# Attention and layer norm in a chain of five stages: turns placed next to scores and value products, bias on VectorE, layer norm as a pipeline

## What was changed

In TensorE's program a slot's `extra(..., 0)` now comes before the first turn (except in slot 7), and the second turn before `extra(..., 1)`. The bias of the feed-forward norm moves from ScalarE to VectorE. In slot 7 the denominator of the first half is computed before the mask is laid for the second half. The layer norm phase is unrolled over the sequences, with two buffers for each intermediate (four for the centred values) and two banks for each product, in an order in which several sequences are under way at a time.

```diff
--- before.py
+++ after.py
@@ -1120,16 +1120,18 @@
                     scored = prev if h < 3 else cur
                     if cur:
                         project(it, h)
+                    if h < SLOTS - 1:
+                        extra(it, h, 0, cur, prev, prev2)
                     if turned:
                         turn(it, h - 4, 0)
-                    extra(it, h, 0, cur, prev, prev2)
+                    if h == SLOTS - 1:
+                        extra(it, h, 0, cur, prev, prev2)
                     if scored:
                         scores(it, h - 3, 0)
                     if turned:
                         mix(it, h - 4, 0)
+                        turn(it, h - 4, 1)
                     extra(it, h, 1, cur, prev, prev2)
-                    if turned:
-                        turn(it, h - 4, 1)
                     if h == 7 and prev:
                         gate_up(it - 1, 2, it, cur)
                     if cur:
@@ -1209,10 +1211,6 @@
                 act.activation(rstd[:, :], bank_f[:, :], ACT.Ln, bias=const["eps"][:, 0:1]).then_inc(lv_ready.sem, 1)
                 act.wait_ge(lv_ready.sem, lv_ready.at(ft, 1))
                 act.activation(rstd[:, :], rstd[:, :], ACT.Exp, scale=-0.5).then_inc(rstd_ready.sem, 1)
-
-            def add_bias(ft):
-                act.wait_ge(xh_ready.sem, xh_ready.at(ft, 1))
-                act.activation(xn[:, :], xn[:, :], ACT.Identity, bias=chan[:, 1:2]).then_inc(xn_ready.sem, 1)
 
             def gelu(ft, i):
                 r = slice(0, HR[i])
@@ -1260,8 +1258,6 @@
                         exponential(it, h - 3, 1)
                     if 2 in v:
                         copy_values(it, v[2])
-                    if h == 6 and prev:
-                        add_bias(it - 1)
 
             act.preload_act_table_set(EXP_LN_SET)
             act.wait_ge(zeroed.sem, 5)
@@ -1336,6 +1332,10 @@
                 ve.wait_ge(rstd_ready.sem, rstd_ready.at(ft, 1))
                 ve.scalar_tensor_tensor(out=xn[:, :], in0=cen[:, :], scalar=chan[:, 0:1], in1=rstd[:, :],
                                         op0=ALU.mult, op1=ALU.mult).then_inc(xh_ready.sem, 1)
+
+            def add_bias(ft):
+                ve.wait_ge(xh_ready.sem, xh_ready.at(ft, 1))
+                ve.tensor_scalar(xn[:, :], xn[:, :], chan[:, 1:2], None, ALU.add).then_inc(xn_ready.sem, 1)
 
             def gated(ft, i):
                 r = slice(0, HR[i])
@@ -1372,16 +1372,17 @@
                         if h < 7:
                             denominator(it, h - 3, 0)
                         center(it, h - 3, 1)
+                        if h == 7:
+                            denominator(it, h - 3, 0)
                         if cur or h < 2:
                             lay_mask(it, h - 2, 1)
-                        if h == 7:
-                            denominator(it, h - 3, 0)
                     if prev2 and h == 0:
                         gated(it - 2, 2)
                     if prev and h == 4:
                         residual(it - 1, (it + SEQS - 1) % SEQS)
                     if prev and h == 6:
                         scale_normed(it - 1)
+                        add_bias(it - 1)
 
             ve.memset(xs[HD:P, 0:1], 0.0)
             ve.memset(fs[HD:P, 0:1], 0.0).then_inc(zeroed.sem, 1)
@@ -1468,12 +1469,13 @@
 
     with ExitStack() as ctx:
         m = Memory(ctx, nc, prefix)
-        res = m.sb("res", [P, T])
-        cen = m.sb("cen", [P, T])
-        sq = m.sb("sq", [P, T])
-        lv = m.sb("lv", [P, T])
-        rstd = m.sb("rstd", [P, T])
-        bank = [m.bank(f"bank{i}") for i in range(2)]
+        res = m.sb("res", [P, 2, T])
+        cen = m.sb("cen", [P, 4, T])
+        sq = m.sb("sq", [P, 2, T])
+        lv = m.sb("lv", [P, 2, T])
+        rstd = m.sb("rstd", [P, 2, T])
+        bank_m = [m.bank(f"bank_m{i}") for i in range(2)]
+        bank_v = [m.bank(f"bank_v{i}") for i in range(2)]
         res_ready, mean_ready, cen_ready = m.counter("res_ready"), m.counter("mean_ready"), m.counter("cen_ready")
         sq_ready, var_ready, lv_ready = m.counter("sq_ready"), m.counter("var_ready"), m.counter("lv_ready")
         rstd_ready, x_written = m.counter("rstd_ready"), m.counter("x_written")
@@ -1481,35 +1483,81 @@
 
         @block.tensor
         def _(pe):
-            with pe.Fori(0, SEQS) as b:
+            def mean(b):
                 pe.wait_ge(res_ready.sem, b + 1)
-                pe.matmul(bank[0][:, :], const["mean"][:, :], res[:, :], start=True, stop=True).then_inc(mean_ready.sem, 1)
+                if b >= 2:
+                    pe.wait_ge(cen_ready.sem, b - 1)
+                pe.matmul(bank_m[b % 2][:, :], const["mean"][:, :], res[:, b % 2, :],
+                          start=True, stop=True).then_inc(mean_ready.sem, 1)
+
+            def variance(b):
                 pe.wait_ge(sq_ready.sem, b + 1)
-                pe.matmul(bank[1][:, :], const["mean"][:, :], sq[:, :], start=True, stop=True).then_inc(var_ready.sem, 1)
+                if b >= 2:
+                    pe.wait_ge(lv_ready.sem, b - 1)
+                pe.matmul(bank_v[b % 2][:, :], const["mean"][:, :], sq[:, b % 2, :],
+                          start=True, stop=True).then_inc(var_ready.sem, 1)
+
+            for k in range(SEQS + 1):
+                if k < SEQS:
+                    mean(k)
+                if k >= 1:
+                    variance(k - 1)
 
         @block.scalar
         def _(act):
-            with act.Fori(0, SEQS) as b:
-                act.preload_act_table_set(EXP_LN_SET)
+            def square(b):
                 act.wait_ge(cen_ready.sem, b + 1)
-                act.activation(sq[:, :], cen[:, :], ACT.Square).then_inc(sq_ready.sem, 1)
+                if b >= 2:
+                    act.wait_ge(var_ready.sem, b - 1)
+                act.activation(sq[:, b % 2, :], cen[:, b % 4, :], ACT.Square).then_inc(sq_ready.sem, 1)
+
+            def inverse_deviation(b):
                 act.wait_ge(var_ready.sem, b + 1)
-                act.activation(lv[:, :], bank[1][:, :], ACT.Ln, bias=const["eps"][:, 0:1]).then_inc(lv_ready.sem, 1)
+                if b >= 2:
+                    act.wait_ge(x_written.sem, b - 1)
+                act.activation(lv[:, b % 2, :], bank_v[b % 2][:, :], ACT.Ln, bias=const["eps"][:, 0:1])\
+                   .then_inc(lv_ready.sem, 1)
                 act.wait_ge(lv_ready.sem, b + 1)
-                act.activation(rstd[:, :], lv[:, :], ACT.Exp, scale=-0.5).then_inc(rstd_ready.sem, 1)
+                act.activation(rstd[:, b % 2, :], lv[:, b % 2, :], ACT.Exp, scale=-0.5).then_inc(rstd_ready.sem, 1)
+
+            act.preload_act_table_set(EXP_LN_SET)
+            for k in range(SEQS + 1):
+                if k < SEQS:
+                    square(k)
+                if k >= 1:
+                    inverse_deviation(k - 1)
 
         @block.vector
         def _(ve):
-            with ve.Fori(0, SEQS) as b:
-                x = xT[:, bass.ds(b * T, T)]
-                ve.tensor_tensor(res[:, :], x, x0T[:, bass.ds(b * T, T)], ALU.add).then_inc(res_ready.sem, 1)
+            def add(b):
+                if b >= 2:
+                    ve.wait_ge(cen_ready.sem, b - 1)
+                    ve.wait_ge(mean_ready.sem, b - 1)
+                x = xT[:, b * T:(b + 1) * T]
+                ve.tensor_tensor(res[:, b % 2, :], x, x0T[:, b * T:(b + 1) * T], ALU.add).then_inc(res_ready.sem, 1)
+
+            def center(b):
                 ve.wait_ge(res_ready.sem, b + 1)
                 ve.wait_ge(mean_ready.sem, b + 1)
-                ve.tensor_tensor(cen[:, :], res[:, :], bank[0][:, :], ALU.subtract).then_inc(cen_ready.sem, 1)
-                ve.wait_ge(cen_ready.sem, b + 1)
+                if b >= 4:
+                    ve.wait_ge(x_written.sem, b - 3)
+                ve.tensor_tensor(cen[:, b % 4, :], res[:, b % 2, :], bank_m[b % 2][:, :], ALU.subtract)\
+                  .then_inc(cen_ready.sem, 1)
+
+            def write_x(b):
                 ve.wait_ge(rstd_ready.sem, b + 1)
-                ve.tensor_tensor(x, cen[:, :], rstd[:, :], ALU.mult).then_inc(x_written.sem, 1)
-
+                ve.tensor_tensor(xT[:, b * T:(b + 1) * T], cen[:, b % 4, :], rstd[:, b % 2, :], ALU.mult)\
+                  .then_inc(x_written.sem, 1)
+
+            add(0)
+            add(1)
+            for k in range(SEQS + 2):
+                if k < SEQS:
+                    center(k)
+                if k + 2 < SEQS:
+                    add(k + 2)
+                if k >= 2:
+                    write_x(k - 2)
 
 
 def expert_phase(nc, prefix, xT, const, w, out):
```

## What the kernel has to compute

```python
def attn_layer(x, Wqkv, qs, ksc, Wo):          # 16 heads of 64, window 32
    q, k, v = split(x @ Wqkv)                  # into heads
    q, k = l2norm(q) * qs, l2norm(k) * ksc
    q = q * cos * scale + rotate_half(q) * sin * scale
    k = k * cos / scale + rotate_half(k) * sin / scale
    # each window of 32 queries looks at its own and the previous window
    attn = softmax(where(mask, -max, q @ k.T * 8), -1)
    return (attn @ v) @ Wo

def ffn_layer(x, g, bln, W1, b1, W2, b2):
    xn = (x - mu) / jnp.sqrt(var + 1e-05) * g + bln
    a, gate = jnp.split(xn @ W1 + b1, 2, -1)   # 341 channels each
    return a * gelu(gate) @ W2 + b2

for layer in range(6):
    x = attn_layer(shift_tokens(x), ...) + x
    x = ffn_layer(shift_tokens(x), ...) + x
x = layernorm(x + x0)                          # x0: the input of attention
```

## Baseline

| | |
|---|---|
| median of 3 runs | 5614.18 us (5612.95 to 5621.78) |
| profiled execution | 5614.01 us, span 5612.1 us |
| mean granted TensorE clock | 0.966 |
| busy TensorE / VectorE / ScalarE / GpSimd | 90% / 75% / 64% / 70% of the span |

### One profiled run, no edit

The page is one execution under the profiler, slowest core; times in us unless marked ns, Lnnn a source line. Parts: engine busy times, 40 slices in busy tenths (PEclk is TensorE's granted clock), DMA queues, the critical chain, the costliest instruction groups (busy, mean ns, idle before and its releaser), DMA issues. The chain is left out here.

```text
span 5612.1 us, 115070 instructions
## 1 busy us (share of the span) xinstructions
PE 5032.5 (90%) x35572; PEld 2620.9 (47%) x35572; DVE 4228.8 (75%) x7371; ACT 3587.7 (64%) x6073; POOL 3942.2 (70%) x3460
## 2 busy tenths in 40 slices
PE   6777699999999999999999999999999966777798
PEld 2323255555555555555555555555555522332243
DVE  5777577877787778777878787878787835777666
ACT  5666467677766776777667766776677645666333
POOL 5777677777777777777777777777777715877400
PEclk8999899999999999999999999999999978999899
DMA  0000233334333443334333443334333300000000
GB/s 25 1 1 0 64 97 98 96 99 111 99 96 95 109 105 96 95 98 112 101 95 97 109 106 95 97 97 114 99 97 97 99 18 11 1 1 0 19 6 9
DMA packets 288616, 401.74 MB, mean 72 GB/s; under 512 B 99673, under 2 KB 107341, under 8 KB 288021
## 3 DMA queue, kind: packets, MB, share of 16 engines
q1 hardware_dynamic: 288468, 400.27, 28.3%
HBM read 24.72 MB, written 2.10 MB: 5 GB/s over the span
## 5 line engine op out<-in xcount | busy, mean ns | idle before, releaser
L1436 POOL TENSOR_TENSOR at_qn<-at_t,at_rn 128x512 f32<-128x512 f32 x768 | 961.4, 1273 | 575.9 <-ACT at_rn L1171 410.4
L1179 ACT ACTIVATE at_pr<-at_sc 128x384 f32<-128x384 f32 x768 | 396.3, 516 | 660.7 <-DVE at_sc L1306 660.2
L1302 DVE TENSOR_REDUCE at_mx<-at_bank_s 128x4 f32<-128x384 f32 x768 | 424.9, 553 | 510.8 <-PE at_bank_s L1006 509.4
L1006 PEld LDWEIGHTS at_bank_s<-at_qk 64*64 64x64 f32 x12288 | 530.7, 133 | 581.0 <-issue 581.0
L645 POOL TENSOR_TENSOR s_hc<-s_h,s_csb 128x512 f32<-128x512 f32 x512 | 637.0, 1268 | 234.1 <-DVE s_h L549 208.0
L1443 POOL TENSOR_TENSOR at_pr<-at_pr,at_rden 128x384 f32<-128x384 f32 x768 | 634.9, 827 | 219.4 <-DVE at_rden L1325 218.8
L1006 PE MATMUL at_bank_s<-at_qk 64*64 64x96 f32 x12288 | 676.0, 249 | 0.0
L262 PE MATMUL s_bank_y<-s_hc,ident 128*128 128x512 f32 x1024 | 543.6, 658 | 56.7 <-DVE s_y L507 56.7
L1417 POOL TENSOR_TENSOR at_sq<-at_sq 128x512 f32<-128x512 f32 x384 | 487.4, 1269 | 96.0 <-ACT at_sq L1161 96.0
L1016 PEld LDWEIGHTS at_bank_t<-ident,at_pr 128*96 128x96 f32 x3072 | 346.1, 126 | 405.1 <-issue 383.4
L1320 DVE TENSOR_REDUCE at_den<-at_pr 128x4 f32<-128x384 f32 x768 | 422.1, 550 | 142.9 <-ACT at_pr L1179 134.9
(11 more groups left out here) (189 smaller groups left out, 9703.4 us busy)
## 6 DMA issues: line engine op xcount, KB each, us to landing
at_qk<-at_qn SPq DMA_DIRECT2D x1536, 128.0 KB, 2.4
at_vals<-at_vtok SPq DMA_DIRECT2D x384, 192.0 KB, 2.5
at_vals<-at_vtok SPq DMA_DIRECT2D x384, 128.0 KB, 2.5
at_vals<-at_vtok SPq DMA_DIRECT2D x288, 64.0 KB, 2.1
at_xs<-xT SPq DMA_DIRECT2D x48, 128.0 KB, 2.3
at_w_qk<-in_at_w_qkv SPq DMA_DIRECT2D x96, 64.0 KB, 2.1
at_fs<-xT SPq DMA_DIRECT2D x48, 128.0 KB, 2.2
at_xs<-xT SPq DMA_DIRECT2D x48, 127.8 KB, 2.4
```

What stands on the lines that cost most here:

```text
L1006: mm = pe.matmul(bank_s[f][rows, i * KB:(i + 1) * KB], qk[rows, r, u, 0, LOOK + c:LOOK + c + QB], qk[rows, r, u, 1, c:c + KB], start=False ...
L1436: pool.tensor_tensor(qn[:, j, half, :], t[:, j, 2 * half, :], rn[:, :], ALU.mult)\
```

## Timing with the edit

About level: a run takes 0.45% more time than it did.

The changed kernel takes 5639.66 us (median of 5 runs, 5635.3 to 5645.8) against 5612.95 us: a ratio of 1.0045 (95% interval 1.0031 to 1.0060). It is slower by about 27 us, and TensorE was granted more clock than before, not less (0.975 against 0.966).

The account below looks back on a forecast made before the run. The busiest engine was to bound the pipelined layer norm, TensorE attention. 5614 us less 40 (layer norm) plus 23 (attention) gave 5597 us, between 5560 and 5635; faster 0.56, the same 0.24, slower 0.20.

Parts of the forecast that it names:

- Both halves of the sum: Layer norm between the stages: about 40 us gained; attention: about 23 us lost.
- The layer norm saves about 40 us.: Layer norm between the stages, run as a pipeline: 23 to 33 us in place of 68 us.
- The 23 to 33 us for the phase: Layer norm as a pipeline: 7 us to fill, then seven periods of 2.2 to 3.7 us.
- The wait for the bias (0.9 us a pass) is hardly worth anything.: Attention, TensorE's bias wait: little gained, since VectorE's rotation and ScalarE's gelu come later in that slot and do not move.
- 0.5 us from the wait for the probabilities, 0.2 us from fewer switches.: Attention, per pass: 0.5 us won of a 0.75 us wait, perhaps 0.2 us from fewer tile-shape switches.
- The norm product waits 0.7 us in the two slots without a second extra product.: Attention: the later turn delays the sum of squares, so the norm product waits 0.7 us in these two slots.
- That is 1.2 us a pass lost.: Attention: 1.2 us a pass lost against 0.7 won, 48 times, about +23 us.
- it prolongs slot 7: Attention: the bias on VectorE prolongs slot 7 rather than hides it; no separate size given.
- The strongest counter-case, 5660 us: Attention: norm product delayed in every slot, 8 times 0.25 us a pass more, adding 60 to 90 us.

## Afterwards

### Why the prediction was wrong

The forecast was 5597 us, between 5560 and 5635, with a slight lean to faster; the measured time is 5639.7 us against 5613 us. Both halves of the sum had the right sign, a gain in the layer norm and a loss in attention, and the loss was three times as large as forecast (74 us in place of 23).

The main cause of the slowdown is the first turn of each slot (the transpose of four blocks of probabilities), moved behind the other product. With it put back alone the kernel takes 5532.3 us, 1.4% less than the kernel before, in place of 5639.7 us, 0.45% more. ScalarE runs in order, with the copy of the turned tile between its two squares; the later turn delays the second square, GpSimd's sum of squares and the norm product that needs it. With the second square moved ahead of the copy, and TensorE's late turn left alone, the kernel takes 5559.4 us and the two slots of a pass in which the norm product had waited are back at their old 9.29 and 8.24 us.

**"The layer norm saves about 40 us."** Right, and a little low: the layer norm alone gives 46 us (5616.7 to 5570.4). The 23 to 33 us for the phase came from a period of 2.2 to 3.7 us, with products of 2.07 us at the upper end; the phase took 16.7 us. In the pipeline TensorE is granted 0.97 of its clock, not 0.54, a product takes 1.02 us, and the period is 1.92 us, three vector steps. By an estimate from these rows, fifteen products that are 1.05 us shorter (the first one still had the upper clock) make 16 us of the gain; the prediction had no term for the clock.

**"The wait for the bias (0.9 us a pass) is hardly worth anything."** Right. With the turn back and the bias on VectorE, slot 7 takes 11.02 us as before; the wait moved to the gelu, 1.0 us a pass.

**"0.5 us from the wait for the probabilities, 0.2 us from fewer switches."** Right in size: 0.44 us in slot 0, where that wait is, and 0.24 us over four other slots. But the late first turn won neither, for both are there with the first turn put back. The wait shrinks from 31.8 to 5.1 us because the denominator is computed ahead of the mask and so 0.59 us earlier; the 0.24 us go with the second turn ahead of the other product, and that fewer switches of tile shape are the reason was not shown.

**"The norm product waits 0.7 us in the two slots without a second extra product."** The mechanism, the slots and nearly the size are right: the waits are 0.52 and 0.59 us, and the slots get 0.70 and 0.85 us longer.

**"That is 1.2 us a pass lost."** This is the step that failed. Two delays of 0.7 us are already 1.4; the sum booked 1.2, with no working for the difference, and so left nothing for the bias on VectorE, though the text said that it prolongs slot 7. Measured, the loss is 2.30 us a pass. The four combinations of the two parts, in us a pass, all with the new layer norm, second turn and denominator:

| | bias on ScalarE | bias on VectorE |
|---|---|---|
| first turn early | 79.37 | 79.37 |
| first turn late | 80.26 | 81.67 |

The late turn alone costs 0.89 us, since slot 7 gives back 0.80 of what slots 2, 4 and 6 lose. The bias alone costs 0.00. Together they cost 2.30 us, and the 1.41 us above the turn's own share are an interaction. The places below are counted from the first product of slot 7, in means of 42 passes. VectorE reaches the bias after 1.93 us in either case. With the first turn early, ScalarE's exponentials, which the denominator needs, end only after 2.57 us, and GpSimd's multiply begins after 2.38 us: the bias takes 0.49 us and fills idle time. With it late, slot 6 ends late, and what ScalarE and GpSimd do without waiting for its end lies earlier in slot 7: the exponentials end after 1.72 us and the multiply begins after 1.52 us. Now the bias takes 1.37 us beside the multiply, and all of it stands before a denominator that is ready: this starts after 3.23 us in place of 1.82 us with the bias on ScalarE, 1.41 us later, and so does the rotation behind it. With the bias read from PSUM it takes 0.75 us, and 0.62 of the 1.41 us are gone; the other 0.79 us are about what the bias takes without the wait.

So 2.30 lost less 0.68 won is 1.62 us a pass. Over attention as a whole the trace has 74 us, in place of the 23 forecast. With the 46 us of the layer norm the sum is 5613 + 74 - 46 = 5641, close to the 5639.7 measured.

The strongest counter-case, 5660 us, came nearer than the forecast for a wrong reason: a delay of the norm product in every slot. It appeared in two, 84 times in 42 passes. Its working does not come out either: 8 times 0.25 us in 48 passes is 96 us, not 60 to 90.

### What to carry to other kernels

When an instruction is moved later on one engine, walk the in-order program of the engine that consumes it: what stands behind the consumer moves too, even if it has nothing to do with it. Price a move to another engine at the point where the other parts of the same change leave it, and look at what the engine that it contends with does just then, and at whether the engine that takes it over is idle there or has ready work behind it. Here the moved bias cost nothing with the turn early, the late turn alone 0.89 us a pass, and the two together 2.30. A wait that vanishes from the list has been won only if the distance between two fixed points of the loop shrinks.

### What the runs showed of the hardware

One operation had three durations. VectorE's addition of a per-partition scalar to 128x512 float32 took 0.486 us from SBUF to SBUF when it began with GpSimd idle, 1.374 us when a GpSimd multiply had begun 0.41 us before it, and 0.751 us from PSUM in the same place (means of 42). The profile books the wait as a longer instruction, not as idle time.

That GpSimd multiply takes 1.27 us in the five kernels in which VectorE's scaling of the norm (two tensor inputs in SBUF) ends before it, and 1.50 to 1.51 us in the three in which the scaling overlaps its first 0.38 or 0.39 us, also in the one in which the bias is on ScalarE. The scaling keeps its 0.74 to 0.75 us. The multiply behind it takes 1.45 us where the long bias runs 0.32 us into it, and 1.27 us otherwise. This makes the 2.91 us of the pair in the changed kernel, 2.74 us with the bias from PSUM and 2.50 us with the first turn put back. No run took the overlap with the scaling away alone.

When the long bias began, 1.09 us of the running multiply were left; with its own 0.49 us that makes 1.58, and it took 1.37. So in each of the three overlaps (the scaling and the multiply, that multiply and the bias, the bias and the next multiply) the later instruction gets longer by the overlap less 0.14 to 0.20 us. It waits for most of what is left of the instruction in front; these traces do not show that it waits for all of it.

The Trainium skill, SBUF — State Buffer, Who interferes with whom, says that `tensor_scalar` in a 2-port mode and GpSimd exclude each other for the whole instruction; the trace agrees that the later one waits, and falls short of the whole by the numbers just given. The same section has an instruction of VectorE with two SBUF inputs contend with GpSimd's reads, which fits the 1.50 us. VectorE: DVE Perf Modes, Why PSUM operands drop a tier, in the same Trainium skill, says that an operand in PSUM rules the 2-port mode out; the 0.75 us and the missing wait agree.

The layer norm phase entered at a granted clock of 1.00 (2.4 GHz) in both kernels, right behind attention. Before the change TensorE then ran lone products with gaps of 1.5 to 2.8 us, the clock fell to 0.50 (1.2 GHz) after the first of them, before the second, and it stayed there to the end of the phase: 0.54 over a window of 69 us in which TensorE was busy 32.3. In the changed kernel it was busy 16.4 of 23 us and was granted 0.97. A product took 2.07 us at the lower level and 1.02 us at the upper.
